# Mixture-of-experts tiles without padding rows: the last tile of an expert is loaded as the rows that end with its last row

**Trace summary.** The page is one execution under the profiler, slowest core; times in us unless marked ns, Lnnn a source line. Parts: engine busy times, 40 slices in busy tenths (PEclk is TensorE's granted clock), DMA queues, the critical chain, the costliest instruction groups (busy, mean ns, idle before and its releaser), DMA issues.

```text
span 720.0 us, 17532 instructions
## 1 busy us (share of the span) xinstructions
PE 541.3 (75%) x5567; PEld 433.9 (60%) x5567; DVE 508.0 (71%) x1659; ACT 359.3 (50%) x860; POOL 305.4 (42%) x431
## 2 busy tenths in 40 slices
PE   4789999998821118992588999898713999999991
PEld 2567777776510017881456767665512999999881
DVE  5879898888348883443599999999654565656653
ACT  2157777776723104440156767766712555555440
POOL 5512232221110027735761226565777455545553
PEclk9889999999965558996689999999965999999997
DMA  5444444432000003332545546432115222344333
GB/s 173 145 126 134 125 130 130 144 109 79 17 15 1 0 11 88 102 81 74 151 131 164 167 147 171 136 111 85 36 50 147 62 76 75 109 132 114 112 116 115
DMA packets 100136, 73.62 MB, mean 102 GB/s; under 512 B 13408, under 2 KB 93408, under 8 KB 99888
## 3 DMA queue, kind: packets, MB, share of 16 engines
q1 hardware_dynamic: 88512, 53.64, 25.8%
q0 software_dynamic: 6816, 14.10, 6.6%
q10 hardware_dynamic: 4720, 4.77, 2.4%
HBM read 43.18 MB, written 30.93 MB: 103 GB/s over the span
## 4 chain that ended last, share of the span: by engine, by line
PE 51%; DVE 20%; issue 10%; POOL 6%; DMA 5%; ACT 5%; SPq 1%; DVEq 1%; POOLq 0%; ACTq 0%
PE bank L1063 12%; PE bank L1053 11%; PE bank L837 7%; PE bank L988 5%; PE bank L865 5%; PE bank L853 5%; DVE MX L1236 4%; POOL HT L619 3%; DVE PT L1469 2%; DMA QS_N<-MH 2%; ACT OT L767 2%; PE bank L941 2%; ACT XT_HL_WR L743 2%; PE bank L899 1%; PE bank L910 1%
## 5 line engine op out<-in xcount | busy, mean ns | idle before, releaser
L710 ACT ACTIVATE PT<-bank 128x512 f32<-128x512 f32 x256 | 151.9, 597 | 96.0 <-PE bank L853 93.8
L1236 DVE TENSOR_REDUCE MX<-bank 128x4 f32<-128x512 f32 x256 | 172.9, 681 | 21.2 <-PE bank L865 19.1
L865 PE MATMUL bank<-KS,QS_N 96*128 96x128 f16 x1024 | 104.3, 227 | 15.7 <-DVE MX L1236 12.0
L1063 PE MATMUL bank<-WALL,HT 128*128 x780 | 104.9, 282 | 8.9 <-issue 5.4
L670 POOL DMA_INDIRECT returned<-PT,META_ROW x78 | 77.2, 990 | 74.2 <-DVE PT L1588 61.7
L1063 PEld LDWEIGHTS bank<-WALL,HT 128*128 128x128 f32 x780 | 96.4, 193 | 19.8 <-issue 18.1
L865 PEld LDWEIGHTS bank<-KS,QS_N 96*128 96x128 f16 x1024 | 77.7, 103 | 39.7 <-DVE MX L1236 15.9
L1053 PE MATMUL bank<-XGT,XT_HL_WR 128*128 128x256 f32 (+1 forms) x468 | 101.1, 354 | 0.0
L853 PE MATMUL bank<-QS_N,KS 98*128 98x512 f16 x256 | 97.9, 388 | 2.5 <-DMA QS_N<-MH 1.6
L1053 PEld LDWEIGHTS bank<-XGT,XT_HL_WR 128*128 128x128 f32 x468 | 79.6, 198 | 6.7 <-issue 0.3
L808 ACT ACTIVATE XGT<-bank 128x128 f32<-128x128 f32 (+1 forms) x78 | 25.8, 330 | 109.6 <-PE bank L837 109.5
(11 more groups left out here) (239 smaller groups left out, 900.7 us busy)
## 6 DMA issues: line engine op xcount, KB each, us to landing
spread<-XT_HL_WR SPq DMA_DIRECT2D x96, 128.0 KB
QS_N<-spread SPq DMA_DIRECT2D x128, 48.0 KB
KS<-spread SPq DMA_DIRECT2D x32, 192.0 KB
PT<-dispatched SPq DMA_DIRECT2D x39, 132.0 KB
WALL<-in_w SPq DMA_DIRECT2D x8, 578.0 KB
CT<-in_ctx SPq DMA_DIRECT2D x32, 128.0 KB, 2.8
returned<-PT SPq DMA_DIRECT2D x39, 64.0 KB
WALL<-in_w ACTq DMA_DIRECT2D x8, 256.0 KB, 2.8
```

What stands on the lines that cost most here:

```text
L710: nc.scalar.activation(PT[:, c, 4 * g:4 * g + 4, :].rearrange("p j q -> p (j q)"), ST[i % 2][:, :], ACT.Exp, scale=SCALE[layer]).then_inc( ...
L865: last = nc.tensor.matmul(MB[i % 2][:, j * P:(j + 1) * P], QS[0:96, m.r, J * g + j, c * P:(c + 1) * P], KS[0:96, m.r, g, c * P:(c + 1) * P ...
L1063: last = nc.tensor.matmul(bank[6 + a.u][:, c * D:(c + 1) * D], HT[:, a.u, m, c * P:(c + 1) * P], WALL[:, bass.ds(r + (W1COLS[layer] + m * ...
L1236: V.tensor_reduce(out=MX[:, m.u, 2 * J * g + c:2 * J * (g + 1):2], in_=MB[i % 2][:, :].rearrange("p (j k) -> p j k", j=J), op=ALU.max, axi ...
```

**Timings so far.**

| | before |
|---|---|
| time, median of three | 721.35 us |
| time of the profiled execution, its span | 721.78 us, 720.0 us |
| TensorE matmul busy | 541.3 us, 75% |
| VectorE busy | 508.0 us, 71%, 1659 instructions |
| ScalarE busy | 359.3 us, 50% |
| GpSimd busy | 305.4 us, 42% |
| chain that ended last | PE 51%, DVE 20%, issue 10%, POOL 6%, DMA 5%, ACT 5% |

**Reference program.**

```python
logits = xt @ gate_w.T
probs = jax.nn.softmax(logits, axis=-1)
top_w, top_i = jax.lax.top_k(probs, 2)
top_w = top_w / (top_w.sum(axis=-1, keepdims=True) + 1e-09)
h = jnp.einsum('td,ndh->tnh', xt, w1) + b1          # 128 -> 512
h = jax.nn.gelu(h, approximate=False)
out_all = jnp.einsum('tnh,nhd->tnd', h, w2) + b2     # 512 -> 128
sel = jnp.take_along_axis(out_all, top_i[:, :, None], axis=1)
out = (sel * top_w[:, :, None]).sum(axis=1)
...
x = x + jnp.tanh(g_ffn[1]) * out
```

**Change tried.** The regions begin 256 rows later, and the 256 rows at the start of each region are set to zero once, early in the kernel. No padding is written behind the counted end. In the shifted regions a tile starts at its first row less the number of rows that it is short of 256: an expert's last tile begins early enough to end with the expert's last row, so it holds rows of the tile before it (or zeros) at its front. A mask marks those extra places, and a predicated copy gives them row numbers behind the real results. Tiles that no expert needs now read the zeros at the very front.

```diff
-        ("region_share", one * (np.arange(E)[None, :] * (REG // P))),
+        ("region_share", one * (np.arange(E)[None, :] * (REG // P) + TILE // P)),
...
                 if p == 0:
-                    sp.dma_start(xs[E * REG:, :], pads_in[E * TILE:, :]).then_inc(pads, 16)
+                    sp.dma_start(xs.rearrange("(e r) w -> e r w", e=E)[:, 0:TILE, :], pads_in).then_inc(pads, 16)
...
-            def pad_regions():
-
-                act.wait_ge(counts_ready, 1)
-                for e in range(E):
-                    r = act.value_load(CNTI[0:1, e:e + 1], min_val=0, max_val=T)
-                    act.dma_start(xs[bass.ds(r + e * REG, TILE), :],
-                                  pads_in[e * TILE:(e + 1) * TILE, :]).then_inc(region_pads, 16)
...
-                pool.wait_ge(pads, 16)
-                pool.wait_ge(region_pads, 16 * E)
-                pool.sem_inc(groups_done, 1)
...
-                    for k in range(3):
+                    for k in range(4):
                         last = nc.tensor.matmul(PA[:, k * NTM:(k + 1) * NTM], VALUES[:, k:k + 1].broadcast_to([P, P]), PLACE[:, 0:NTM],
                                                 start=True, stop=True)
...
-                V.tensor_copy(CNTI[:, :], BASE[:, NEEDED - 1, :]).then_inc(counts_ready, 1)
...
-                                     op1=ALU.add, accum_out=needed))
-                tt(last, limit, count, ALU.is_ge)
-                link(V.scalar_tensor_tensor(out=VALUES[:, 2:3], in0=last, scalar=float(NEEDED), in1=needed, op0=ALU.mult, op1=ALU.max))
-                ts(SPARE[:, 0, 0:n], index, total, ALU.is_ge)
-                link(V.tensor_scalar(out=SPARE[:, 1, 0:n], in0=index, scalar1=total, scalar2=float(E * REG // TILE), op0=ALU.subtract,
-                                     op1=ALU.add))
-                tt(SPARE[:, 0, 0:n], SPARE[:, 0, 0:n], SPARE[:, 1, 0:n], ALU.mult)
+                                     op1=ALU.add, accum_out=VALUES[:, 2:3]))
+                tt(VALUES[:, 3:4], limit, row, ALU.subtract)
...
-                tt(SPARE[:, 0, 0:n], start, SPARE[:, 0, 0:n], ALU.add)
-                link(V.tensor_scalar(out=TBL[:, 0, 0:n], in0=SPARE[:, 0, 0:n], scalar1=float(TILE), scalar2=None, op0=ALU.mult))
-                link(V.tensor_scalar(out=STARTF[:, 0:n], in0=SPARE[:, 0, 0:n], scalar1=float(TILE), scalar2=None, op0=ALU.mult))
+                link(V.tensor_copy(FILLED[:, 0, 0:n], filled))
+                link(V.scalar_tensor_tensor(out=STARTF[:, 0:n], in0=start, scalar=float(TILE), in1=FILLED[:, 0, 0:n], op0=ALU.mult, op1=ALU.add))
+                link(V.tensor_copy(TBL[:, 0, 0:n], STARTF[:, 0:n]))
...
                 dve.wait_ge(tables_ready, 2)
+                ts(FILLED[:, 1, 0:n], FILLED[:, 0, 0:n], -1.0, ALU.mult, float(TILE), ALU.add)
+                link(V.tensor_tensor(out=IS_PAD[:, 0:n, :], in0=const("place").unsqueeze(1).broadcast_to([P, n, 2]),
+                                     in1=FILLED[:, 1, 0:n].unsqueeze(2).broadcast_to([P, n, 2]), op=ALU.is_lt))
...
                         link(V.tensor_tensor(out=w2, in0=is_second, in1=row[:, :, D + 2], op=ALU.mult))
+                        link(V.copy_predicated(META_ROW[:, a.f, :], IS_PAD[:, a.i, :], PAD_ROWS[:, a.i, :]))
                         V.tensor_tensor(out=META_W[:, a.f, :], in0=w1, in1=w2, op=ALU.add).then_inc(meta, 1)
```

More of the change, by code:

```diff
@@ L113, in constants @@
         cols.append(a)
[L114 to L118, removed]
+    pads = PAD_ROW + TILE * np.arange(TILES[1])[None, :, None] + 2 * p[:, :, None] + np.arange(2)[None, None, :]
+    rows = np.concatenate([B * p + np.arange(B)[None, :], pads.reshape(P, -1)], axis=1).astype(np.int32)
+    return at, np.concatenate(cols, axis=1), rows, np.zeros((E, TILE, ROW), np.float32)
 def head(g, j):
@@ L182, in program @@
     normed = nc.dram_tensor("normed", [T, D], F32, kind="Internal").ap()
-    xs = nc.dram_tensor("dispatched", [E * REG + E * TILE, ROW], F32, kind="Internal").ap()
+    xs = nc.dram_tensor("dispatched", [E * REG, ROW], F32, kind="Internal").ap()
     ys = [nc.dram_tensor(f"returned{k}", [rows, D], F32, kind="Internal").ap()
-          for k, rows in enumerate((TILES[0] * P, PAD_ROW + T + 2 * E * TILE))]
+          for k, rows in enumerate((TILES[0] * P, PAD_ROW + TILES[1] * TILE))]
     spread = nc.dram_tensor("spread", [2, 2, G, J, HD, 3, 2 * P], F16, kind="Internal").ap()
@@ L210, in program @@
         SAME = sb("SAME", [P, P], BF16)
-        ROWS = sb("ROWS", [P, B], I32)
+        ROWS = sb("ROWS", [P, rows_in.shape[1]], I32)
         WALL = sb("WALL", [P, E * max(WCOLS)])
@@ L286, in program @@
         TBL = sb("TBL", [P, 3, NTM], I32)
-        CNTI = sb("CNTI", [P, E], I32)
+        IS_PAD = sb("IS_PAD", [P, NTM, 2], I32)
+        PAD_ROWS = ROWS[:, B:].rearrange("p (i c) -> p i c", c=2)
         BASE = sb("BASE", [P, len(GROUPS) + 1, E])
@@ L290, in program @@
         ROWBASE = sb("ROWBASE", [P, len(GROUPS) + 1])
-        ONE = sb("ONE", [P, 11])
-        VALUES = sb("VALUES", [P, 3], BF16)
+        ONE = sb("ONE", [P, 9])
+        VALUES = sb("VALUES", [P, 4], BF16)
         PLACE = sb("PLACE", [P, P], BF16)
-        SPARE = sb("SPARE", [P, 2, NTM])
+        FILLED = sb("FILLED", [P, 2, NTM])
         XG = PT[:, 0].rearrange("p h q -> p (h q)")[:, 0:6 * ROW].rearrange("p (u c w) -> p u c w", u=3, c=2)
@@ L317, in program @@
          xg_t, xg_kept, h_done, gelu_done, y_done, y_kept, sc0, sc1, sc2, sc3, yl0, yl1, yl2, yl3, xa0, xa1, xa2, xa3, xa4, xa5, so0, so1, so2, so3, yg0, yg1, yg2, yg3, yg4, yg5, yg6, yg7, combined, stored,
-         settled, g_shift, g_exp, g_mask, g_rank, g_read, g_sum, g_slot, g_weight, scat0, scat1, groups_done, counts_ready, order_ready, order_t, ordered, region_pads, yl4, yl5) = (
+         settled, g_shift, g_exp, g_mask, g_rank, g_read, g_sum, g_slot, g_weight, scat0, scat1, groups_done, order_ready, order_t, ordered, yl4, yl5) = (
             ctx.enter_context(nc.semaphore(n)) for n in """loaded x_first x_second rest_loaded x_loaded experts_loaded cx0 cx1 x_stats x_rstd x_norm front_t
@@ L324, in program @@
             meta xg_t xg_kept h_done gelu_done y_done y_kept sc0 sc1 sc2 sc3 yl0 yl1 yl2 yl3 xa0 xa1 xa2 xa3 xa4 xa5 so0 so1 so2 so3 yg0 yg1 yg2 yg3 yg4 yg5 yg6 yg7 combined stored settled
-            g_shift g_exp g_mask g_rank g_read g_sum g_slot g_weight scat0 scat1 groups_done counts_ready order_ready order_t ordered region_pads yl4 yl5""".split())
+            g_shift g_exp g_mask g_rank g_read g_sum g_slot g_weight scat0 scat1 groups_done order_ready order_t ordered yl4 yl5""".split())
         WRITTEN, SPREAD = (written0, written1), (spread0, spread1)
@@ L429, in rest_of_loads @@
                         sp.dma_start(to, of).then_inc(rest_loaded, 16)
-                padding(p)
-            def padding(p):
                 if p == 0:
-                    sp.dma_start(xs[E * REG:, :], pads_in[E * TILE:, :]).then_inc(pads, 16)
+                    sp.dma_start(xs.rearrange("(e r) w -> e r w", e=E)[:, 0:TILE, :], pads_in).then_inc(pads, 16)
             def matrices(p):
@@ L496, in second_experts @@
             def second_experts():
+                sp.wait_ge(pads, 16)
                 sp.wait_ge(tables_ready, 2)
@@ L502, in second_experts @@
                     sp.wait_ge(meta, before(i - 2))
-                    need = sp.value_load(TBL[0:1, 2, i:i + 1], min_val=1, max_val=NEEDED)
-                    r = sp.value_load(TBL[0:1, 0, i:i + 1], min_val=0, max_val=E * REG + (E - 1) * TILE)
+                    need = sp.value_load(TBL[0:1, 2, i:i + 1], min_val=1, max_val=len(GROUPS))
+                    r = sp.value_load(TBL[0:1, 0, i:i + 1], min_val=0, max_val=(E - 1) * REG + T)
                     sp.wait_ge(groups_done, need)
@@ L523, in load_chunk @@
                     sp.wait_ge(SC[r], 32 * len([g for g in tiles if g % 4 == r]))
-                sp.wait_ge(groups_done, NEEDED)
+                sp.wait_ge(groups_done, len(GROUPS))
                 b = slice(CHUNKS[k][0], sum(CHUNKS[k]))
@@ L778, in values_of @@
                 return blocks[:, :, 0:4:3, 0:HD]
-            def pad_regions():
-                act.wait_ge(counts_ready, 1)
-                for e in range(E):
-                    r = act.value_load(CNTI[0:1, e:e + 1], min_val=0, max_val=T)
-                    act.dma_start(xs[bass.ds(r + e * REG, TILE), :],
-                                  pads_in[e * TILE:(e + 1) * TILE, :]).then_inc(region_pads, 16)
             def expert_layer(layer):
-                if layer == 1:
-                    pad_regions()
                 if layer == 0:
@@ L1373, in tables_by_first_row @@
                 index, tile = const("tile_index")[:, 0:n], const("partition")
-                comparable, valid, minus_k, region, row, limit, key, needed, last, places, offset = (ONE[:, k:k + 1] for k in range(11))
-                count, total = ROWBASE[:, NEEDED - 1:NEEDED], ex[3][:, E - 1:E]
```

(11 more changed lines are left out.)

**Predicted.** A chain of short VectorE instructions was taken to bound the table stretch, then TensorE the tile stage, VectorE close behind. 721.35 - 1.3 (gain) + 1.3 (copy, last six tiles) + about 0.3 (earlier stalls) gave 721.6 us, range 719.6 to 724.6 us.

**Outcome.** The edit cost 0.95% of the run time.

The changed kernel takes 726.96 us, the median of 19 runs (722.69 to 732.75). The kernel before, 19 runs beside it, takes 720.07 us (716.74 to 725.92). The ratio is 1.0095, 95% interval 1.0071 to 1.0119: the change is slower by 6.9 us (5.1 to 8.6 us).

A forecast was written before the change was run, and what follows sets the result against it.

The forecast's parts named there:

- only changes its addresses: At the kernel's start: the earlier pad write was said to change only its addresses; no time was put on it.
- 0.3 us for earlier stalls: Tile stage, before about 678 us: about 0.3 us added for stalls while VectorE recovers later from sums into the output.
- strongest way to slower: Tile stage: VectorE never recovers after the first sum, about twenty tiles pay 0.22 us, 4.4 us against 1.3 gained, 724.4 us.
- The gain: Between last routing and first expert tile: four linked table instructions removed, 0.99 us, plus eight pad stores, 0.3 us; 1.3 us.
- The 0.3 us that the prediction put on the eight pad stores: Stores on idle ScalarE's queue over 9.36 us, said to cost only bandwidth beside the first loads, estimated at 0.3 us.

**Why the prediction was wrong.**

The prediction was 721.6 us, about no change; 726.96 us was measured. The outcome has two causes of nearly the same size, and one gain against them.

**Main cause at the start: a write in eight pieces, 3.9 us.** The prediction said that the early pad write "only changes its addresses" and gave it no price. This step failed. The write changed its shape as well: one contiguous megabyte became eight pieces, one per expert's region. The contiguous write ran as 32 transfers, 16 at a time, in 4.3 us; the eight pieces ran as 24, eight at a time, in 6.5 us. The small transfer of row maxima, issued just behind it, landed after 5.85 us, and TensorE stood for 2.82 us of the first scores (0.2 us before).

With the changed kernel's early write in sixteen pieces at separate addresses, into a tensor of its own, and the zeros written late, the ratio fell from 1.0095 to 1.0041, by 0.0054 or 3.9 us (an estimate from both intervals: 1.5 to 6.2 us); that wait fell to 0.41 us. With one contiguous early write the ratio was 1.005, with none 1.0033. Eight pieces at another place were not tried.

In the traces the first product with the first attention's output matrix begins at 60.01 and 59.65 us with eight pieces, at 57.31, 57.54, 57.02 and 53.84 us with a contiguous write or sixteen pieces, and at 55.92 and 55.30 us without one. Leaving out 53.84 us, eight pieces against sixteen or one are 2.1 to 3.0 us there; where the rest of the 3.9 us is paid, if it is more than noise, no trace shows. The clock is not the cause. In the changed kernel's trace it fell to its lower level, 1.2 GHz (0.50), at 19.4 us, ahead of the write at 29.09 us, and in the trace of the kernel before at 27.6 us; but in the other trace with eight pieces it fell at 26.8 us, and TensorE waited 2.94 us for the maxima all the same. The clock is a likely reason for the 53.84 us: in that trace it stayed at 2.4 GHz from 32.8 us on, in the other three of the group only from 44.5 to 45.0 us on.

The Trainium skill, "DMA: Bandwidth & Descriptors", section "Why a DMA increments its semaphore by 16 and not by 1", says that a copy runs on the largest number of engines, at most 16, that divides the slowest dimension, sizes of 1 left out, of both of its access patterns. By that rule eight pieces use eight engines and sixteen use sixteen. The record of transfers here agrees: eight at a time, 6.5 us, against sixteen at a time, 4.3 and 4.5 us.

**Second cause, in the tile stage: the predicated copy, 3.1 us.** The prediction priced it at 1.6 us in all: 0.22 us on some six tiles at the end, and 0.3 us for earlier stalls. The mechanism was right, VectorE with less to spare beside the sums; the term was mis-sized, because the forecast let VectorE recover between the sums. Put alone into the kernel before, the copy took the time to a ratio of 1.0043 (1.0017 to 1.007), 3.1 us. By the tile it cost less than said: a step, from one tile's bias addition to the next, that VectorE paced went from 3.39 to 3.52 us, 0.13 us.

But it was paid over a longer stretch. In the first 16 steps, before a chunk is summed into x, TensorE sets the pace (no idle time of TensorE shows in either trace) and nothing is lost: 60.88 us with the copy, 60.84 us before. After that VectorE falls behind at each sum (1.97 us every six tiles) and where it waits for a scatter of results to land, which the prediction did not name. With 0.21 us to spare per tile in place of 0.34 us it catches up less before the next of them, and TensorE waits for its result banks: it stands for 4.87 of the last 20 steps' 82.95 us, where it was 2.46 of 79.78 us. VectorE is busy 3.3 us longer in these steps and stands as long as before. (In the changed kernel's own trace the two stretches take 62.04 and 81.52 us; in the three other traces of it with the copy, 60.88 to 61.21 and 81.86 to 83.21 us.) The prediction had this course as its strongest way to slower, that VectorE never recovers after the first sum and about twenty tiles pay, and priced it at 4.4 us.

**The gain was read rightly.** The four linked table instructions had 0.99 us in the trace of before; from the copy of the counts to the last table the changed kernel needs 6.98 us where it was 8.17 us, 1.2 us less. The two instructions added behind the tables hid behind the first load: from the copy of the counts to the first bias addition it is 23.15 us before and 21.72 us after. Of the 1.3 us forecast, 1.4 us came in this trace; in the others with the changed table it was 1.0 to 1.5 us. The 0.3 us that the prediction put on the eight pad stores came from no row, and what they cost by themselves was not tried.

**The sum.** 3.9 + 3.1 - 1.2 = 5.8 us, of 6.9 us measured with an interval from 5.1 to 8.6 us. With the mark folded into an instruction that was there anyway and the zeros written late, the kernel took 715.67 us, ratio 0.9945, so nothing else in the change costs what these two do. A smaller third cost stays open: with the copy kept and the early write in sixteen pieces, 3.1 - 1.2 us would make a ratio of 1.0026, and 1.0041 (1.0019 to 1.0063) was measured.

**What to carry to other kernels.**

When a write is moved to other addresses, look at how many pieces it falls into and what small transfer comes right behind it: a megabyte that nothing waited for until much later cost 3.9 us more in eight pieces than in sixteen, and what the traces show of it is a longer wait of TensorE for an 8 KB transfer issued behind it. Where one engine follows the pacing one with a third of a microsecond to spare per step and has a lump of work or a wait every few steps, the spare time is already spent on those; 0.13 us more per step that it paced came through here as 3.1 us, all of it in the last 20 of 36 steps. Before an instruction is added to such an engine, see whether an operand of one that is there can carry it.

**What the runs showed of the hardware that was not expected.**

A copy within DRAM of the same 1,081,344 bytes ran as 24 transfers in three rounds of eight where its access pattern had eight pieces (6.5 us in the changed kernel, 5.8 to 6.2 us in the other traces), and as 32 in two rounds of sixteen where it had sixteen pieces (4.5 us) or was contiguous (3.6 to 4.3 us).

A tensor_scalar on 128 x 2 numbers took 0.16 us in 19 of the 39 tiles of the kernel before and 0.20 to 0.23 us in the other 20; a scalar_tensor_tensor in its place took 0.15 to 0.17 us in all 39 with the mark folded. These rows are of the kernel before and of that with the mark folded and the zeros late, each from a step that VectorE paced, the first of 3.39 us, the second of 3.20 us:

```profile
696.23 0.21 DVE L1571 TENSOR_SCALAR PICK<-PICK 128x2 f32<-128x2 f32 x1
```

```profile
693.13 0.15 DVE L1556 SCALAR_TENSOR_TENSOR PICK<-PICK,IS_PAD 128x2 f32<-128x2 f32 x1
```

Why the two differ, and why the first has two durations, was not tried.
